# Contracting 192 channels as 128 and 64 rows with row tiles on TensorE, in a four-layer image block

## Chip, cores and metric

One Trainium2 chip, all 8 cores; each computes one 16 x 16 image of 192 channels, and no core waits for another. The metric is the device time of the slowest core in microseconds. All arithmetic is float32.

## What is computed

Four layers, one after the other, on x of 256 tokens (16 x 16) by 192 channels:

- L0 and L3: an attention block with a layer norm, windows of 14 x 14 (the image is padded to four windows, so one full window, two edges and a corner), 12 heads of 16 channels with relative positions, a projection, then a second norm and an MLP with 768 hidden channels.
- L1: a norm and a bottleneck of 12 hidden channels with a gate.
- L2: a Fourier transform over the image, two layers of block-diagonal complex weights, and the transform back.

```python
xn = layernorm(x) * g + b
qkv = windows(xn) @ qkv_w + qkv_b                # 192 -> 576
attn = softmax(q * HD**-0.5 @ k.T + rel_h + rel_w)
x = x + unwindow((attn @ v) @ proj_w + proj_b)
xn2 = layernorm(x) * g2 + b2
x = x + gelu(xn2 @ mlp_w1 + mlp_b1) @ mlp_w2 + mlp_b2   # 192 -> 768 -> 192
# L1
h = layernorm(x) @ W1 + b1                        # 192 -> 12
x = x + (h * sigmoid(1.702 * h)) @ W2 + b2
```

## The kernel before

Each engine runs one instruction stream that is written out by hand, and semaphores order them. PSUM is one tensor `ps` of 8 banks of 512 columns. TensorE contracts over partitions. The 192 channels are therefore cut into two chunks of CH = 96: `xnT` (the normed tokens with channels on partitions), `x_win` (the same in window order), `w_qkv`, the MLP's `w1` and the L1 weights all have 96 rows and two chunks k. Each product of 192 channels is two calls, k = 0 and k = 1, in one bank. A float32 call is two instructions on TensorE, each with a weight load of its own; a transpose is one.

A norm (class Norm, five of them: N1 and N2 of L0 and L3, and one in L1): DVE normalises each of the two token tiles into `x_n` (L224), TensorE transposes it in two calls of 96 channels (L230) into two banks, and when both tiles are done ACT and DVE evict one bank each into `xnT`, with gain and bias (L236, L241). Between, TensorE runs products of an idle operand (`keep_warm`, L167) whose result nobody reads. TensorE then waits for both evictions.

The front of an attention block on TensorE (`front_pe`): Q in two halves of 96 outputs and the first half of K (`project_half`, L434); 32 products for the relative positions (L450), four at a time in column tiles of 32, which wait for Q's evictions by ACT (`q_saved`, L821); the second half of K (L434); V of the full window (L460), which waits for the window copies of POOL; the relative positions turned by products with the identity (`turned`, L483); V of the three small windows (L470) in three column tiles. Then the scores start (L516), with ACT's copies of the turned positions into `q_img` (L838) ahead of them. DVE writes the relative positions' second part, masks, the second K half and the values (L709 to L721), and the border values (L738).

The MLP (`mlp_pe`): six hidden chunks f of 128; each first-layer product (L655) is two calls, ACT's gelu evicts it from one of three banks to `hT` (L863), and from f = 2 on the second-layer products of f - 2 for both token tiles (L648) stand between. DVE adds each tile's result to `x_res` (L806) and, in L0, takes the statistics for the next norm.

All weights are loaded by SP's queue: for L0 at the start, for the rest from 40 us on. The relative positions' loads wait until their tile is zeroed.

## Time and profile before

| | |
|---|---|
| median of 3 runs | 137.29 us (137.29 to 137.42) |
| the profiled execution | 137.28 us |
| its span, slowest core (all: 134.1 to 135.5) | 135.5 us |
| PE (matmul) busy | 128.3 us, 95% |
| PEld (weight load) busy | 105.8 us, 78% |
| ACT / DVE / POOL busy | 78.3 / 73.1 / 23.4 us |
| chain that ended last | PE 82%, DVE 14% |

The span runs from the first to the last instruction of a core. PE is TensorE's matmuls, PEld its weight loads, which overlap. In a timeline each row is a run of like instructions on one engine: start in us, length in us, engine, line, operation, tiles and shapes, and how many. `96*128 96x256` is weights of 96 rows and 128 columns and a moving operand of 96 rows and 256 columns. The lengths hold each instruction's latency, so rows of PE overlap; the pace is the distance from start to start.

### The profile page before, as it was taken

What the parts mean: (1) busy time and instruction counts of PE and PEld (TensorE: products, weight loads), DVE (VectorE), ACT (ScalarE), POOL (GpSimd) and SP (SyncE); (2) the same over time, 40 slices, a digit from 0 to 9 for tenths busy, and PEclk for the clock granted to TensorE, in tenths of its full rate; (3) what the DMA queues carried; (4) which work ended last, traced back from release to release, by engine and by line L of the source; (5) the groups of instructions that cost most, each with busy time, mean ns of one, the idle gap of its engine ahead of it and who ended that gap; (6) DMA issues with size and microseconds to landing.
All of it is one profiled execution on the core that took longest, in us unless ns stands there. A gap on an engine that the chain in (4) does not pass through costs nothing.

```text
span 135.5 us, 3426 instructions; the slowest of 8 cores (134.1 to 135.5 us)
## 1 busy us (share of the span) xinstructions
PE 128.3 (95%) x1344; PEld 105.8 (78%) x1344; DVE 73.1 (54%) x239; ACT 78.3 (58%) x235; POOL 23.4 (17%) x52
## 2 busy tenths in 40 slices
PE   6999999999999979998999999999989999998992
PEld 6987977576868869996778897888766767787991
DVE  6511867997877570044301471558898797473002
ACT  4557088599669337261526018639689696816420
POOL 8026400100000059307200003600010000003000
PEclk9999999999999999999999999999999999999999
DMA  4659940000007860398100000000000000000001
GB/s 93 144 91 105 219 126 9 5 0 0 5 0 139 209 189 15 63 192 230 37 0 5 0 0 0 5 0 5 0 7 0 0 5 0 5 0 0 5 0 58
DMA packets 5544, 6.66 MB, mean 49 GB/s; under 512 B 552, under 2 KB 4264, under 8 KB 5528
## 3 DMA queue, kind: packets, MB, share of 16 engines
q1 hardware_dynamic: 5384, 6.34, 21.9%
q8 instruction: 11, 0.18, 0.5%
q10 hardware_dynamic: 144, 0.10, 0.3%
q14 instruction: 5, 0.04, 0.1%
HBM read 6.24 MB, written 0.20 MB: 47 GB/s over the span
## 4 chain that ended last, share of the span: by engine, by line
PE 82%; DVE 14%; issue 1%; POOL 1%; POOLq 0%
PE ps L167 12%; PE ps L542 10%; PE ps L516 10%; PE ps L655 8%; PE ps L434 6%; PE ps L483 6%; PE ps L648 5%; PE ps L562 4%; PE ps L595 3%; DVE neg_max L772 2%; PE ps L527 2%; DVE probs L778 2%; DVE q_img L731 2%; DVE x_n L224 2%; PE ps L450 2%; PE ps L460 2%
## 5 line engine op out<-in xcount | busy, mean ns | idle before, releaser
L853 ACT ACTIVATE probs<-ps,neg_max 112x196 f32<-112x196 f32 (+1 forms) x62 | 26.2, 438 | 9.1 <-DVE neg_max L772 8.8
L167 PE MATMUL ps<-idle_operand 128*128 128x128 f32 x166 | 24.2, 301 | 1.1 <-DVE idle_operand L1157 1.1
L167 PEld LDWEIGHTS ps<-idle_operand 128*128 128x128 f32 x166 | 22.7, 215 | 1.7 <-DVE idle_operand L1157 1.1
L772 DVE TENSOR_REDUCE neg_max<-ps 112x2 f32<-112x392 f32 (+2 forms) x32 | 17.4, 549 | 5.1 <-PE ps L516 2.9
L516 PE MATMUL ps<-L_k_win,q_img 124*112 124x196 f32 x96 | 19.8, 335 | 0.4 <-issue 0.4
L542 PE MATMUL ps<-constants_and_vectors,probs 112*98 112x112 f32 (+1 forms) x124 | 18.1, 270 | 1.1 <-DVE probs L778 1.1
L542 PEld LDWEIGHTS ps<-constants_and_vectors,probs 112*98 112x98 f32 (+1 forms) x124 | 11.8, 127 | 7.3 <-DVE probs L778 4.7
L778 DVE TENSOR_SCALAR probs<-probs,inv 112x196 f32<-112x196 f32 (+1 forms) x62 | 17.0, 316 | 0.1
L516 PEld LDWEIGHTS ps<-L_k_win,q_img 124*112 124x112 f32 x96 | 14.8, 176 | 2.4 <-issue 2.4
L853 ACT ACTIVATION_READ_ACCUMULATOR probs<-ps,neg_max 112x1 f32 (+1 forms) x62 | 13.3, 215 | 0.0
L359 ACT COPY probsT<-ps 98x448 f32<-98x448 f32 (+1 forms) x24 | 13.2, 556 | 0.2
L177 ACT ACT_TABLE_LOAD x9 | 11.5, 1283 | 1.3 <-PEq L1226 1.2
L655 PE MATMUL ps<-xnT,L_w 96*128 96x256 f32 x48 | 11.8, 382 | 0.0
L806 DVE TENSOR_TENSOR x_res<-x_res,ps 128x192 f32<-128x192 f32 x4 | 1.4, 349 | 17.9 <-PE ps L648 17.9
L863 ACT ACTIVATE hT<-ps,constants_and_vectors 128x256 f32<-128x256 f32 x12 | 5.7, 472 | 7.4 <-PE ps L655 7.4
L420 POOL TENSOR_TENSOR x_res<-x_res,vectors_along_channels 128x192 f32<-128x192 f32 x4 | 2.4, 590 | 43.9 <-DVE x_n L224 43.9
L655 PEld LDWEIGHTS ps<-xnT,L_w 96*128 96x128 f32 x48 | 8.8, 190 | 1.2 <-ACT xnT L236 0.3
L205 ACT ACTIVATE L_ln_std<-L_ln_moments,epsilon 128x1 f32<-128x1 f32 x8 | 2.4, 295 | 11.8 <-DVE L_ln_moments L200 11.8
L648 PE MATMUL ps<-L_w,hT 128*128 128x192 f32 x48 | 9.1, 326 | 0.0
L648 PEld LDWEIGHTS ps<-L_w,hT 128*128 128x128 f32 x48 | 8.3, 190 | 0.4
L838 ACT COPY q_img<-ps 28x512 f32<-28x512 f32 x8 | 4.6, 576 | 6.8 <-PE ps L483 6.6
L236 ACT ACTIVATE xnT<-ps,constants_and_vectors 96x256 f32<-96x256 f32 x5 | 2.8, 561 | 9.1 <-PE ps L230 9.1
(108 smaller groups left out, 185.9 us busy)
## 6 DMA issues: line engine op xcount, KB each, us to landing
L_w<-in_L_conv_mlp_w SPq DMA_DIRECT2D x4, 576.0 KB, 8.6
L_w_qkv<-in_L_conv_qkv_w SPq DMA_DIRECT2D x2, 432.0 KB, 6.6
L_w_proj<-in_L_proj SPq DMA_DIRECT2D x2, 288.0 KB, 6.5
vectors_along_channels<-in_along SPq DMA_DIRECT2D x1, 384.0 KB, 5.0
L_k_win<-in_key_onehot SPq DMA_DIRECT2D x4, 85.8 KB
L_rel_pos<-in_L_rel_pos SPq DMA_DIRECT2D x12, 24.5 KB, 2.2
dft<-in_dft SPq DMA_DIRECT2D x1, 288.0 KB, 5.8
idft<-in_idft SPq DMA_DIRECT2D x1, 288.0 KB, 6.6
```

The costliest lines, as they stand in the source:

```text
L167: nc.tensor.matmul(ps[:, bank, 0:128], idle[:, :], idle[:, :], start=True, stop=True)
L177: nc.scalar.activation(unused[:, n:n + 1], epsilon[:, 0:1], function)
L359: copy(dst, PT[u][:, 0:cols]).then_inc(pt_saved[by_vector(u)], 1)
L434: mm = nc.tensor.matmul(ps[0:CH, bank, 0:TOK], w_qkv[:, k, at:at + CH], xnT[:, k, :], start=k == 0, stop=k == 1)
L483: mm = nc.tensor.matmul(dst, rel_tok[m][:, b, heads, :].rearrange("p e k -> p (e k)"), ident, start=m == 0 and b == 0, stop=m == 1 and b = ...
L516: mm = nc.tensor.matmul(S[bank][0:QHALF, t, :], q_img[:, n, QHALF * t:QHALF * t + QHALF], k_win[:, n // HH, 0, :], start=True, stop=True, ...
L542: mm = nc.tensor.transpose(PT[u][:, at:at + q], probs[0:q, u % RING, t, HALF * k:HALF * k + HALF], start[0:q, 0:q])
L648: return nc.tensor.matmul(ps[:, Y_BANKS[t], 0:C], hT[:, f, 128 * t:128 * t + 128], w2[:, f, :], start=f == 0, stop=f == FT - 1)
L655: mm = nc.tensor.matmul(ps[:, H_BANKS[f % 3], 0:TOK], w1[:, k, 128 * f:128 * f + 128], xnT[:, k, :], start=k == 0, stop=k == 1)
L772: nc.vector.tensor_reduce(neg_max[0:q, s % RING, 0:n], S[s % 3][0:q, 0:n, :], AXX, ALU.max, negate=True).then_inc(max_done, 1)
L778: nm = nc.vector.tensor_scalar(probs[0:q, p % RING, t, :], probs[0:q, p % RING, t, :], inv[0:q, p % RING, t:t + 1], None, ALU.mult)
L853: ex = nc.scalar.activation(probs[0:q, s % RING, t, :], S[s % 3][0:q, t, :], ACT.Exp, bias=neg_max[0:q, s % RING, t:t + 1], accum_out=sums ...
```

## The change

- The channels are cut into chunks of 128 and REST = 64 rows. `xnT` and `x_win` have 128 partitions; in the second chunk of `xnT` the 64 rest channels stand twice, in rows 0 to 63 and 64 to 127.
- The transposes: one call for channels 0 to 127, and two products of the last 64 channels with the identity, which put them into partitions 0 to 63 and 64 to 127 of the other bank.
- Q and K: for both halves g the 128-row product first, then both 64-row products, half 0 from rows 0 to 63 and half 1 from rows 64 to 127 (`rest_rows`), into two banks. The second K half moves ahead of the relative positions. Q and K signal once per pair.
- V and L1 take rows 0 to 63 for their second chunk.
- The MLP: the six first-layer chunks in three pairs in the same way, in four banks instead of three, and all of them ahead of the second layer; then all six second-layer products of token tile 0, then those of tile 1.
- Weights are laid out for this on the host; the qkv weights are loaded by two DMAs instead of one.

```diff
@@ transposes_pe
-                for c in range(2):
-                    mm = nc.tensor.transpose(ps[0:CH, self.banks[c], 128 * t:128 * t + 128],
-                                             x_n[:, t, c * CH:(c + 1) * CH], ident)
+                at = slice(128 * t, 128 * t + 128)
+                nc.tensor.transpose(ps[:, self.banks[0], at], x_n[:, t, 0:128], ident)
+                for n in range(2):
+                    mm = nc.tensor.matmul(ps[rest_rows(n), self.banks[1], at], x_n[:, t, 128:C], ident,
+                                          start=True, stop=True, skip_group_check=True)
@@ attention_block
-            P_BANKS, H_BANKS, Y_BANKS, IDLE_BANK = (6, 7), (1, 2, 3), (4, 5), 2
+            P_BANKS, H_BANKS, Y_BANKS, IDLE_BANK = (6, 7), (1, 2, 3, 0), (4, 5), 2
-            qkv_loads = [(w_qkv[:, :, :], a[f"{L}_conv_qkv_w"].rearrange("(k p) n -> p k n", p=CH))]
+            qkv_loads = [(w_qkv[:, 0:4 * C], a[f"{L}_qkv"]), (w_qkv[0:REST, 4 * C:], a[f"{L}_v_rest"])]
@@ front_pe
+            def chunk_rows(k):
+                return slice(0, 128 if k == 0 else REST)
+
+            def v_weights(k):
+                return w_qkv[chunk_rows(k), 2 * C:3 * C] if k == 0 else w_qkv[chunk_rows(k), 4 * C:]
...
-                def project_half(bank, at):
-                    for k in range(2):
-                        mm = nc.tensor.matmul(ps[0:CH, bank, 0:TOK], w_qkv[:, k, at:at + CH], xnT[:, k, :],
-                                              start=k == 0, stop=k == 1)
+                def project(banks, at, at_rest):
+                    for g in range(HALVES):
+                        nc.tensor.matmul(ps[0:CH, banks[g], 0:TOK], w_qkv[:, at + g * CH:at + g * CH + CH], xnT[:, 0, :],
+                                         start=True, stop=False)
+                    for g in range(HALVES):
+                        rows = rest_rows(g)
+                        mm = nc.tensor.matmul(ps[0:CH, banks[g], 0:TOK], w_qkv[rows, at_rest:at_rest + CH],
+                                              xnT[rows, 1, :], start=False, stop=True)
                     return mm
-                for g in range(HALVES):
-                    project_half(Q_BANKS[g], g * CH).then_inc(q_product, 1)
-                project_half(K_BANKS[0], C).then_inc(k_product, 1)
+                project(Q_BANKS, 0, 3 * C).then_inc(q_product, 1)
+                project(K_BANKS, C, 3 * C + CH).then_inc(k_product, 1)
                 pe.wait_ge(rel_loaded, 16 * len(rel_loads))
...
-                project_half(K_BANKS[1], C + CH).then_inc(k_product, 1)
...
-                                              x_win[:, k, HALF * t:HALF * t + HALF], w_qkv[:, k, 2 * C:],
+                                              x_win[chunk_rows(k), k, HALF * t:HALF * t + HALF], v_weights(k),
...
-                        mm = nc.tensor.matmul(ps[p:p + REAL[w], V_BANKS[1], 0:C], x_win[:, k, at:at + REAL[w]],
-                                              w_qkv[:, k, 2 * C:], start=k == 0, stop=k == 1, skip_group_check=True)
+                        mm = nc.tensor.matmul(ps[p:p + REAL[w], V_BANKS[1], 0:C], x_win[chunk_rows(k), k, at:at + REAL[w]],
+                                              v_weights(k), start=k == 0, stop=k == 1, skip_group_check=True)
@@ mlp_pe
-                for f in range(FT):
-                    if f >= 3:
-                        pe.wait_ge(h_saved, f - 2)
-                    for k in range(2):
-                        mm = nc.tensor.matmul(ps[:, H_BANKS[f % 3], 0:TOK], w1[:, k, 128 * f:128 * f + 128],
-                                              xnT[:, k, :], start=k == 0, stop=k == 1)
-                    mm.then_inc(h_product, 1)
-                    if f >= 2:
-                        pe.wait_ge(h_saved, f - 1)
-                        for t in range(TILES):
-                            second_product(f - 2, t)
-
-                for t in range(TILES):
-                    for f in (FT - 2, FT - 1):
+                for pair in range(FT // 2):
+                    if pair == 2:
+                        pe.wait_ge(h_saved, 2)
+                    for n in range(2):
+                        f = 2 * pair + n
+                        nc.tensor.matmul(ps[:, H_BANKS[f % 4], 0:TOK], w1[:, 128 * f:128 * f + 128], xnT[:, 0, :],
+                                         start=True, stop=False)
+                    for n in range(2):
+                        rows, at = rest_rows(n), MLP + 128 * pair
+                        mm = nc.tensor.matmul(ps[:, H_BANKS[(2 * pair + n) % 4], 0:TOK], w1[rows, at:at + 128],
+                                              xnT[rows, 1, :], start=False, stop=True)
+                    mm.then_inc(h_product, 2)
+                for t in range(TILES):
+                    for f in range(FT):
                         pe.wait_ge(h_saved, f + 1)
                         mm = second_product(f, t)
                     mm.then_inc(y_product, 1)
@@ bottleneck
-                    mm = nc.tensor.matmul(ps[0:HID, H_BANK, 0:TOK], w1[:, k, :], xnT[:, k, :], start=k == 0, stop=k == 1)
+                    rows = slice(0, 128 if k == 0 else REST)
+                    mm = nc.tensor.matmul(ps[0:HID, H_BANK, 0:TOK], w1[rows, k, :], xnT[rows, k, :],
+                                          start=k == 0, stop=k == 1)
```

## Rows read from the trace of the kernel before

**Rows 1.** The page: chain that ended last by engine, and one group of instructions.
```profile
PE 82%; DVE 14%; issue 1%; POOL 1%; POOLq 0%
...
L863 ACT ACTIVATE hT<-ps,constants_and_vectors 128x256 f32<-128x256 f32 x12 | 5.7, 472 | 7.4 <-PE ps L655 7.4
```

**Rows 2.** Timeline of PE, front of L0: start us, us, operation, count.
```profile
7.55 0.60 PE L230 MATMUL ps<-constants_and_vectors,x_n 128*96 128x128 f32 x4
7.99 0.83 PE L167 MATMUL ps<-idle_operand 128*128 128x128 f32 x6
8.91 2.80 PE L434 MATMUL ps<-xnT,L_w_qkv 96*96 96x256 f32 x12
11.64 1.37 PE L450 MATMUL ps<-L_rel_pos,qT 96*32 96x84 f32 x64
12.95 1.10 PE L434 MATMUL ps<-xnT,L_w_qkv 96*96 96x256 f32 x4
13.89 1.46 PE L460 MATMUL ps<-L_w_qkv,x_win 96*98 96x192 f32 x8
15.19 1.06 PE L483 MATMUL ps<-constants_and_vectors,rel_by_token_rows 128*128 128x128 f32 x8
16.08 1.06 PE L483 MATMUL ps<-constants_and_vectors,rel_by_token_cols 128*128 128x128 f32 x8
...
17.89 2.21 PE L516 MATMUL ps<-L_k_win,q_img 124*112 124x196 f32 x12
20.04 1.09 PE L483 MATMUL ps<-constants_and_vectors,rel_by_token_rows 128*64 128x128 f32 x8
21.05 0.75 PE L516 MATMUL ps<-L_k_win,q_img 124*112 124x196 f32 x3
```

**Rows 3.** Timeline of all engines, front of L0: SP's queue, ACT and DVE.
```profile
3.48 3.82 SPq L172 DMA_DIRECT2D L_rel_pos<-in_L_rel_pos  x6
...
10.89 0.47 ACT L821 ACTIVATE qT<-ps,constants_and_vectors 96x256 f32<-96x256 f32 x1 [0.26 <-PE ps L434]
...
15.92 0.54 DVE L721 TENSOR_TENSOR L_v_win<-ps,vectors_along_channels 98x384 f32<-98x384 f32 x1
...
17.17 2.38 ACT L838 COPY q_img<-ps 28x512 f32<-28x512 f32 x4 [3.31 <-PE ps L483]
...
17.97 1.07 DVE L738 TENSOR_TENSOR L_v_win<-ps,vectors_along_channels 28x192 f32<-28x192 f32 x3 [1.51 <-PE ps L470]
```

**Rows 4.** Timeline of PE, the bottleneck L1 and what follows it.
```profile
62.66 0.71 PE L230 MATMUL ps<-constants_and_vectors,x_n 128*96 128x128 f32 x4 [0.54 <-DVE x_n L224]
63.21 1.06 PE L167 MATMUL ps<-idle_operand 128*128 128x128 f32 x8
64.19 1.03 PE L914 MATMUL ps<-xnT,L_weights 96*12 96x256 f32 x4
65.16 1.38 PE L167 MATMUL ps<-idle_operand 128*128 128x128 f32 x10
66.47 0.91 PE L919 MATMUL ps<-L_weights,L_hid 12*128 12x192 f32 x4
67.31 0.94 PE L167 MATMUL ps<-idle_operand 128*128 128x128 f32 x6
68.08 0.41 PE L989 MATMUL ps<-dft,x_res 128*96 128x288 f32 x1
```

**Rows 5.** Timeline of all engines, second norm of L0.
```profile
49.45 0.42 PE L230 MATMUL ps<-constants_and_vectors,x_n 128*96 128x128 f32 x2 [0.43 <-DVE x_n L224]
...
49.91 0.56 ACT L236 ACTIVATE xnT<-ps,constants_and_vectors 96x256 f32<-96x256 f32 x1 [1.50 <-PE ps L230]
```

**Rows 6.** Timeline of PE, MLP of L0: its first and last products' neighbours.
```profile
50.56 2.83 PE L655 MATMUL ps<-xnT,L_w 96*128 96x256 f32 x12
...
59.73 2.39 PE L167 MATMUL ps<-idle_operand 128*128 128x128 f32 x20
```

**Rows 7.** Timeline of all engines, end of the MLP of L0.
```profile
60.16 0.34 DVE L806 TENSOR_TENSOR x_res<-x_res,ps 128x192 f32<-128x192 f32 x1
```

More of the change, by code:

```diff
@@ L116, in build @@
         x_n = sb("x_n", [128, TILES, C])
-        xnT = sb("xnT", [CH, 2, TOK])
+        xnT = sb("xnT", [128, 2, TOK])
         hT = sb("hT", [128, FT, TOK])
@@ L235, in save_act @@
                 act.wait_ge(ln_transposed, self.base + TILES)
-                nc.scalar.activation(xnT[:, 0, :], ps[0:CH, self.banks[0], 0:TOK], ACT.Identity,
+                nc.scalar.activation(xnT[:, 0, :], ps[:, self.banks[0], 0:TOK], ACT.Identity,
                                      scale=vector(self.gain, 0), bias=vector(self.bias, 0)).then_inc(ln_saved[0], 1)
@@ L240, in save_dve @@
                 dve.wait_ge(ln_transposed, self.base + TILES)
-                nc.vector.tensor_scalar(xnT[:, 1, :], ps[0:CH, self.banks[1], 0:TOK], vector(self.gain, 1),
+                nc.vector.tensor_scalar(xnT[:, 1, :], ps[:, self.banks[1], 0:TOK], vector(self.gain, 1),
                                         vector(self.bias, 1), ALU.mult, ALU.add).then_inc(ln_saved[1], 1)
@@ L862, in mlp_act @@
                     act.wait_ge(h_product, f + 1)
-                    nc.scalar.activation(hT[:, f, :], ps[:, H_BANKS[f % 3], 0:TOK], ACT.Gelu, bias=b1[:, f:f + 1]
+                    nc.scalar.activation(hT[:, f, :], ps[:, H_BANKS[f % 4], 0:TOK], ACT.Gelu, bias=b1[:, f:f + 1]
                                          ).then_inc(h_saved, 1)
@@ L1171, in pairs, with by_chunk @@
     return v.reshape(-1, 2, CH).transpose(2, 1, 0).reshape(CH, -1)
+def by_chunk(v):
+    v = np.asarray(v, np.float32).reshape(C, -1)
+    return np.stack([v[0:128], np.concatenate([v[128:], v[128:]])], 1).reshape(128, -1)
 def rows_of(v, rows=128):
@@ L1188, in layout @@
     for L in ("L0", "L3"):
-        for k in ("qkv_w", "mlp_w1", "mlp_w2"):
-            shared[f"{L}_conv_{k}"] = a[f"{L}_conv_{k}"]
+        shared[f"{L}_conv_mlp_w2"] = a[f"{L}_conv_mlp_w2"]
+        qkv, w1 = a[f"{L}_conv_qkv_w"], a[f"{L}_conv_mlp_w1"]
+        rest = qkv[128:].reshape(REST, 3, 2, CH)[:, 0:2].transpose(2, 0, 1, 3).reshape(128, C)
+        shared[f"{L}_qkv"], shared[f"{L}_v_rest"] = np.concatenate([qkv[0:128], rest], 1), qkv[128:, 2 * C:]
+        rest = w1[128:].reshape(REST, FT // 2, 2, 128).transpose(2, 0, 1, 3).reshape(128, MLP // 2)
+        shared[f"{L}_w1"] = np.concatenate([w1[0:128], rest], 1)
         shared[f"{L}_rel_pos"] = np.stack([a[f"{L}_conv_rel_pos_{m}"][at].transpose(2, 0, 1).reshape(HD, WS * WS)
@@ L1213, in layout @@
     a["L2_biases"] = np.stack([a[f"L2_conv_b{n}"].reshape(2, CH, 2) for n in (1, 2)]).transpose(2, 0, 1, 3)
-    a["vectors"] = np.concatenate([pairs(columns[n]) for n in VECTORS], 1)
+    a["vectors"] = np.concatenate([rows_of(pairs(columns[n])) if n[3:] in ("q_b", "k_b") else by_chunk(columns[n])
+                                   for n in VECTORS], 1)
     a["ident"], a["head_mask"] = np.eye(128, dtype=np.float32), mask
```

29 lines of the change are left out of this document (16 added, 13 removed).

## The prediction, made before the changed kernel was seen

> **What bounds the kernel now.** I read the page first: the chain of work that ended last lies on TensorE (PE) for 82% of the span [rows 1]. So what counts is how long PE's own stream of instructions takes. The other engines matter only where PE waits. The next view is PE's timeline, read from start to start: the durations overlap, because a matmul's latency is longer than its pace. In the front of the first block [rows 2], between 7.55 and 21.05 us, each group starts when the one before it has been streamed. Two other rows show what the front's end hangs on: ACT's copies of the turned relative positions start right behind PE's turns (17.17 us), and DVE's border values (L738) start behind PE's L470, at 17.97 [rows 3]. The block L3 repeats all this with the same distances.
>
> **Paces from these rows.** Each float32 product is two instructions. An instruction over 128 columns takes 0.111 us (15.19 to 16.08, 8 instructions), one over 192 columns 0.163 (13.89 to 15.19, 8), one over 256 columns 0.215 (12.95 to 13.89 is 0.94 for 4, of which 0.08 is the first weight load) [rows 2]. The single-pass transposes of L230 take 0.11 each (7.55 to 7.99, 4) [rows 2]. L450 runs four column tiles at once: 64 instructions in 1.31 us are 0.020 each, where 84 columns at the pace above would take 0.071 [rows 2]. So float32 instructions of different column tiles run together.
>
> **What a change of tile shape costs.** This is the price that decides, and [rows 4] show it. L167 with full 128x128 weights goes before L914 with 12 columns: 8 instructions need 0.89, the next group starts 0.98 later, so 0.09 is a drain. L914 needs 4 x 0.215 = 0.86 and 0.97 pass: 0.09 of drain and 0.01 of load. L167 x10 takes 1.31 where the pace gives 1.11: 0.20, again 0.09 of drain behind it and 0.11 for a first weight load that nothing hides. L919 has 12 rows, the only small contraction in the kernel: 4 x 0.163 = 0.65, but 0.84 pass, again 0.19. The last L167 x6 takes 0.77 against 0.67: only the exposed load, as the next group has the full shape too. So each change of shape costs 0.09 and then a weight load of its own length: 0.11 for 128 columns, 0.08 for 96, 0.05 for 64, 0.03 for 32. Products of 64 columns fit it: L483 from 20.04 to 21.05 is 8 x 0.107 + 0.05 + 0.09 [rows 2].
>
> **The transposes (five norms).** Before, a token tile had two transposes of 96 channels: 0.22. Now it has one of 128 (0.11), then two matmuls against the identity with 64 weight columns in the two column halves: two passes together, 2 x 0.107, behind a switch of 0.09 + 0.05. The next full shape pays 0.09 + 0.11. For N1 both tiles are ready when PE gets there: 0.11 + 0.36 + 0.31 + 0.36 = 1.14 for 0.44, so the eviction to xnT is 0.70 later. The keep-warm products of L167 pay 0.20 more but have 0.25 us to spare ahead of L434 (7.99 + 6 x 0.111 is 8.66, the products start at 8.91) [rows 2]: +0.70, in both blocks. For N2 the first tile's part lies in PE's wait for the second; the second's was 0.26 (49.45 to 49.71) and becomes 0.11 + 0.11 + 0.36 = 0.58, with ACT's eviction behind it [rows 5]: +0.32, twice. In L1 both tiles come close together (62.66 to 63.21), the stream ends 0.69 later, and here the keep-warm products set the start of L914 (63.21 + 0.89 + 0.09 is 64.19, its start) [rows 4]: 0.69 + 0.20 = +0.89. L914 is now 128 and 64 rows, one switch more: +0.10. Evictions over 128 partitions instead of 96 I cost at nothing: their length follows the columns. Sum of the norms: 1.40 + 0.64 + 0.99 = +3.03.
>
> **The front (twice).** Q and K were 8 calls of two instructions, 6 ahead of the relative positions and 2 behind. Now each pair of outputs takes 4 full instructions (0.86) and 4 of 64 rows. If the two row tiles run together, as the column tiles do, these last 2 x 0.215 = 0.43 instead of 0.86. No row shows two row tiles; the bounds are 0.43 and 0.86, and I take 0.43, since L450 is the nearest row. Three switches to 96 columns come in (Q full to rest, rest to K full, full to rest): 3 x 0.17 = 0.52; the switch ahead of L450 was there. So the stretch ahead of L450 grows from 2.59 to 3.10, though it holds the whole of K, and the 0.86 of the late K half go. q_saved came at 11.36 and PE was ready at 11.55 [rows 2, 3]; now Q ends some 0.7 later, relative to its start, and its evictions are done 0.6 ahead of PE, so no wait appears. V now alternates 128, 64, 128, 64 rows: three switches to 98 columns, 3 x 0.175 = 0.52, and one back to full ahead of L483: 0.20. L470 changes rows once: 0.12. Sum: 0.52 - 0.86 + 0.52 + 0.20 + 0.12 = +0.50. Of the last 0.12 half is covered, because the first score product waits for ACT's copy (17.17 + 0.6) slightly longer than for L470. DVE's masks, key half and values end at 15.92 + 0.54 = 16.46 [rows 3], move with L450 by 0.5 at most, and stay ahead of the scores at 17.89 [rows 2], which move too. I take +0.45: +0.90 for both. The second qkv load is one more issue on SP (0.43); it lies in the time before 3.48, until which SP waits for the zeroing of the relative positions' tile [rows 3].
>
> **The MLP (twice).** Before: 24 instructions at 0.215 and 24 at 0.163 plus the first load give 9.15, and the rows give 9.17 (50.56 to 59.73) [rows 6]. So the interleaving costs PE no wait that could be won. Now three pairs at 0.86 + 0.43 = 3.87, and six switches to 128 columns at 0.20 = 1.20: 5.07 for 5.16, that is -0.10, or -0.20 for both. Waits: pair three needs gelu 2. At 0.47 each [rows 1], behind a pair that is done 1.6 after the start and an eviction latency of 0.16, gelu 2 ends at 2.75; PE gets there at 3.3. Gelu 6 ends at 6.1; it is first used at 5.1 + 10 x 0.163 = 6.7. No stall. Token tile 0 now ends six products before tile 1, so DVE's add and statistics of tile 0 are done when tile 1 comes. Before, the second L806 started at 60.16 though its product was there at 59.73 + 0.20 [rows 7]: -0.23, in L0 only, where the next norm hangs on it.
>
> **Sum.** 3.03 + 0.90 - 0.20 - 0.23 = +3.50. The profiled execution took 137.28 (span 135.5), the median of the runs is 137.29: 140.8.
>
> **The rivals.**
> (a) The weight loads of two row tiles don't run side by side. The column tiles' do. Then ten groups pay a load more, 6 x 0.11 + 4 x 0.08 = +0.96: 141.7. The Trainium skill, TensorE: Matmul & The Clock Gate, Part 3, puts tiles about 4 ns apart, whichever way they are cut; by it the forecast's own case holds, and no row here has row tiles.
> (b) Row tiles don't overlap at all, since both write the same partitions of PSUM, in two banks: ten groups at 0.43 more, +4.3: 145.1.
> (c) A lone product of 64 rows runs in the full shape, without a switch. V loses 0.52 + 0.20, L470 0.12, twice, L914 0.10: -1.8, 139.0. L919 speaks against it: it stands alone, with 12 rows, and pays.
> (d) Faster than before: a tile of 64 rows needs no drain, and its load is hidden in the product before it. The place is every border between 128 and 64 rows; then the front loses 0.52 + 0.52 + 0.20 + 0.12 = 1.36 and the MLP 1.20, twice, and L914 0.10: -5.2, 135.6. It decides from the point where such a border costs less than a third of what it does in the sum, 0.07 instead of 0.20 at 128 columns (3.5 of the 5.2 must go). L919's two borders speak against it; for it, only that its tile has 32 rows and not 64. The Trainium skill, TensorEngine Tiling (Array Packing), Theoretical Speedup, promises up to 2x for dimensions of 64 or less; with that alone, and no price on borders, the result is this case's.
>
> **How the numbers follow.** Sum as worked out 0.55, with 0.5 us either way for the covers. (a) 0.16, (b) 0.08, (c) 0.08, (d) 0.13. The range from the sum down to (c) and up over (a) holds 0.79 of it: 138.8 to 142.5. A difference of 0.2% is about what a measurement can tell from none. Slower: everything but (d), less a little for errors of the sum; faster 0.13, same 0.02, slower 0.85.
>
> **What would show it.** In PE's timeline of the changed kernel: the Q pair's four 64-row instructions within some 0.6 us start to start, the next full group behind a gap of 0.09 and its second instruction 0.30 rather than 0.22 later; L450 starting 3.1 to 3.2 us after the first Q product; five L230 groups some 0.3 to 0.7 longer; the MLP's twelve first-layer products in about 5.1 us; the scores 1.15 us later than 17.89. The forecast is wrong if the 64-row groups start with no gap (then d), if they take 0.86 plus a switch (then b), or if the clock granted to PE falls.

## The result and the profile after

The changed kernel takes 140.88 us (median of 4 runs, 140.30 to 140.97), the kernel before 137.29 (137.20 to 137.42): a ratio of 1.025, 95% interval 1.0238 to 1.0266. It is slower by 2.5%. The profiled execution took 140.97 us; 140.8 was predicted, in a range of 138.8 to 142.5. Every ratio in this document leaves out executions that are over 1.5% above the fastest of their kernel or that have one die at a lower clock, so it can differ from the quotient of the medians, which take in all executions.

Lines have moved by 5 and then by 13 to 17: before's L167, L230, L434, L450, L460, L483, L516, L655, L648, L914, L863 are now L172, L235 and L237, L447 and L451 (128 and 64 rows), L466, L475, L498, L531, L671 and L675 (128 and 64 rows), L663, L930, L878.

The page of the changed kernel, beside [rows 1]:

```profile
span 139.2 us, 3488 instructions; the slowest of 8 cores (137.8 to 139.2 us)
...
PE 132.6 (95%) x1374; PEld 101.2 (73%) x1374; DVE 73.5 (53%) x239; ACT 77.8 (56%) x235; POOL 23.3 (17%) x52
...
PE 83%; DVE 13%; issue 1%; POOL 1%; POOLq 0%
```

PE still sets the end, and it is busy for 4.3 us more, although the attention, 61 us of its stream in both blocks, did not change. The clock granted is full on all cores (1.000), so the time is not the clock's.

PE's timeline of the changed kernel in the front of L0, slowest core, beside [rows 2]:

```profile
9.42 1.07 PE L447 MATMUL ps<-xnT,L_w_qkv 128*96 128x256 f32 x4
10.42 0.68 PE L451 MATMUL ps<-xnT,L_w_qkv 64*96 64x256 f32 x4
11.03 1.10 PE L447 MATMUL ps<-xnT,L_w_qkv 128*96 128x256 f32 x4
12.06 0.68 PE L451 MATMUL ps<-xnT,L_w_qkv 64*96 64x256 f32 x4
12.67 1.37 PE L466 MATMUL ps<-L_rel_pos,qT 96*32 96x84 f32 x64
13.97 2.05 PE L475 MATMUL ps<-L_w_qkv,x_win 128*98 128x192 f32 x8
15.96 1.16 PE L498 MATMUL ps<-constants_and_vectors,rel_by_token_rows 128*128 128x128 f32 x8
...
17.94 0.96 PE L485 MATMUL ps<-L_w_qkv,x_win 128*28 128x192 f32 x12
18.83 2.24 PE L531 MATMUL ps<-L_k_win,q_img 124*112 124x196 f32 x12
```

Four full Q instructions at 0.215 would be 0.86; 1.00 passes (9.42 to 10.42). The four of 64 rows pass in 0.61 (10.42 to 11.03), less than the 0.86 that four in a row would need, plus borders. So the row tiles do run together, and every change between 128 and 64 rows is paid for. From the first Q product to L466 it is 3.25 us (predicted 3.1 to 3.2); V takes 1.99 (13.97 to 15.96) where before it took 1.30.

PE's timeline of the same core at L1, beside [rows 4]:

```profile
64.08 0.33 PE L235 MATMUL ps<-constants_and_vectors,x_n 128*128 128x128 f32 x1 [0.32 <-DVE x_n L229]
64.34 0.44 PE L237 MATMUL ps<-constants_and_vectors,x_n 128*64 128x128 f32 x4
64.72 0.33 PE L235 MATMUL ps<-constants_and_vectors,x_n 128*128 128x128 f32 x1
64.97 0.44 PE L237 MATMUL ps<-constants_and_vectors,x_n 128*64 128x128 f32 x4
65.34 1.16 PE L172 MATMUL ps<-idle_operand 128*128 128x128 f32 x8
66.43 1.13 PE L930 MATMUL ps<-xnT,L_weights 128*12 128x256 f32 x4
67.49 1.38 PE L172 MATMUL ps<-idle_operand 128*128 128x128 f32 x10
```

From the first transpose to L930 it is 2.35 us, for 1.53 before; L930 itself takes 1.06 for 0.97.

**The ledger.** Cores begin their first transpose at different times (6.1 to 7.7 us, when x is there), and from there on their timelines agree to some hundredths. So I compare distances: from the start of the first transpose in L0 to the end of the core's span. Before, it is 127.93 to 127.96 us on all eight cores. After, it is 131.28 to 131.32 on five cores (0, 2, 4, 5, 6), and 131.81, 131.52 and 131.82 on cores 1, 3 and 7. By stretch, start to start, as seen on the five:

| stretch | predicted | measured |
|---|---|---|
| N1, twice | 2 x 0.70 | 2 x 0.69 |
| N2, twice | 2 x 0.32 | 2 x 0.30 |
| L1's norm; L914 | 0.89 + 0.10 | 0.81 + 0.10 |
| front, Q to scores, twice | 2 x 0.45 | 2 x 0.43 |
| attention, twice | 0 | 2 x 0.05 |
| MLP, twice | 2 x -0.10 | 2 x -0.12 |
| end of L0's MLP to L1 | -0.23 | -0.22 |
| sum | +3.50 | +3.36 (131.30 - 127.94) |

The rows are rounded and add up to 3.39. The medians are 3.59 apart, 0.23 more than the distances. At least a part of this is a wait that three cores have and the others don't: in the profiled execution the slowest core, 1, has it, and its 139.2 us are 0.3 above core 5, the longest without it (138.9). PE's timeline of core 3 of the changed kernel, at the first layer of L0's MLP:

```profile
50.67 0.94 PE L172 MATMUL ps<-idle_operand 128*128 128x128 f32 x6
51.71 1.02 PE L671 MATMUL ps<-xnT,L_w 128*128 128x256 f32 x4
```

and the same two rows of core 0:

```profile
50.67 0.94 PE L172 MATMUL ps<-idle_operand 128*128 128x128 f32 x6
51.45 1.10 PE L671 MATMUL ps<-xnT,L_w 128*128 128x256 f32 x4
```

Both arrive at the same time; core 3 starts the MLP 0.26 later, core 1 0.56 and core 7 0.58. Their MLP is then 0.07 shorter, so that 0.2 to 0.5 us stay in the distance. On core 1 the profile calls the wait "issue", time in which it shows no semaphore that PE waits for:

```profile
52.39 1.02 PE L671 MATMUL ps<-xnT,L_w 128*128 128x256 f32 x4 [0.39 <-issue]
```

The DMA view of core 3 from 44 to 48.2 us (queue, packets, MB, share of the 16 engines):

```profile
q1 hardware_dynamic: 363, 0.47, 88.7%
```

and that of core 0 in the same window:

```profile
q1 hardware_dynamic: 1001, 0.99, 90.1%
q8 instruction: 1, 0.02, 1.5%
```

Queue q8 carries instructions, 16 KB at a time. On the five clean cores one such fetch lands in this window. On cores 1, 3 and 7, where the weight loads moved only 0.46 to 0.58 MB for 0.76 to 0.99 elsewhere, it comes after 48.2. This is a correlation, and became the second question for the runs.

### The profile page after: what moved, and what is told of

Its sections match the earlier page's. It is cut to its first block, busy times and chain, and to the rows that moved or that the text cites. A ratio compares the mean times of both kernels' runs of the same rounds, so it can differ in the third digit from the quotient of the medians.

```text
span 139.2 us, 3488 instructions; the slowest of 8 cores (137.8 to 139.2 us)
## 1 busy us (share of the span) xinstructions
PE 132.6 (95%) x1374; PEld 101.2 (73%) x1374; DVE 73.5 (53%) x239; ACT 77.8 (56%) x235; POOL 23.3 (17%) x52
## 4 chain that ended last, share of the span: by engine, by line
PE 83%; DVE 13%; issue 1%; POOL 1%; POOLq 0%
PE ps L172 12%; PE ps L557 10%; PE ps L531 9%; PE ps L663 6%; PE ps L498 6%; PE ps L671 4%; PE ps L577 3%; PE ps L610 3%; PE ps L447 3%; PE ps L475 3%; PE ps L675 3%; DVE neg_max L787 2%; PE ps L542 2%; PE ps L237 2%; DVE probs L793 2%; DVE q_img L746 2%
## 5 line engine op out<-in xcount | busy, mean ns | idle before, releaser
L172 PE MATMUL ps<-idle_operand 128*128 128x128 f32 x166 | 24.5, 303 | 1.1 <-DVE idle_operand L1174 1.1
L172 PEld LDWEIGHTS ps<-idle_operand 128*128 128x128 f32 x166 | 22.5, 214 | 2.6 <-issue 1.5
L531 PE MATMUL ps<-L_k_win,q_img 124*112 124x196 f32 x96 | 19.9, 336 | 0.3 <-issue 0.3
L531 PEld LDWEIGHTS ps<-L_k_win,q_img 124*112 124x112 f32 x96 | 14.8, 176 | 2.3 <-issue 2.3
L243 ACT ACTIVATE xnT<-ps,constants_and_vectors 128x256 f32<-128x256 f32 x5 | 2.8, 566 | 13.8 <-PE ps L237 13.8
L663 PE MATMUL ps<-L_w,hT 128*128 128x192 f32 x48 | 8.3, 330 | 0.0
L663 PEld LDWEIGHTS ps<-L_w,hT 128*128 128x128 f32 x48 | 7.7, 190 | 0.7 <-issue 0.7
L878 ACT ACTIVATE hT<-ps,constants_and_vectors 128x256 f32<-128x256 f32 x12 | 5.0, 471 | 4.6 <-PE ps L675 4.6
L671 PE MATMUL ps<-xnT,L_w 128*128 128x256 f32 x24 | 6.6, 399 | 0.4 <-issue 0.4
L248 DVE TENSOR_SCALAR xnT<-ps,constants_and_vectors 128x256 f32<-128x256 f32 x5 | 2.7, 544 | 7.5 <-PE ps L237 7.5
```

What stands on the lines that cost most here:

```text
L172: nc.tensor.matmul(ps[:, bank, 0:128], idle[:, :], idle[:, :], start=True, stop=True)
L531: mm = nc.tensor.matmul(S[bank][0:QHALF, t, :], q_img[:, n, QHALF * t:QHALF * t + QHALF], k_win[:, n // HH, 0, :], start=True, stop=True, ...
L663: return nc.tensor.matmul(ps[:, Y_BANKS[t], 0:C], hT[:, f, 128 * t:128 * t + 128], w2[:, f, :], start=f == 0, stop=f == FT - 1)
L671: nc.tensor.matmul(ps[:, H_BANKS[f % 4], 0:TOK], w1[:, 128 * f:128 * f + 128], xnT[:, 0, :], start=True, stop=False)
L878: nc.scalar.activation(hT[:, f, :], ps[:, H_BANKS[f % 4], 0:TOK], ACT.Gelu, bias=b1[:, f:f + 1]).then_inc(h_saved, 1)
```

## The experiments

Two questions. First: is the time lost at the borders between tile shapes, and do the row tiles overlap (the sum's theory, against rivals (a), (b) and (d))? Second: what are the waits of single cores? Distances are again from the first transpose to the core's end.

**1. Both 64-row products in one row tile.** The same count, shapes and borders without the overlap. The second product of each pair multiplies with the first one's weights, so the kernel leaves out the second outputs of Q, K and the hidden chunks.

```diff
@@ project
-                        rows = rest_rows(g)
+                        rows = rest_rows(0)
@@ mlp_pe
-                        rows, at = rest_rows(n), MLP + 128 * pair
+                        rows, at = rest_rows(0), MLP + 128 * pair
```

> The changed kernel, with both 64-row products of each pair in rows 0 to 63 (weights and moving operand), so that nothing of a pair can run side by side; the second one multiplies with the first one's rest weights, so Q, K and the hidden chunks of the second outputs are not the reference's. Shapes, counts and borders stay. Theory (row tiles run together, as two instructions of 256 columns in 0.43 us for a pair): each of the ten pairs takes 0.86 instead of 0.43, +4.3 us, about 145.2 against 140.9. Rival (the pair gains little because the weight loads follow each other): ten times 0.43 less a load of about 0.1, +3.3 us. Rival (no overlap): no change, 140.9.

144.93 us (144.61 to 145.25), ratio 1.0554 (1.0535 to 1.0572), for about 145.2 expected. The distance grows by 4.24 to 135.54 on five cores (the other three have the wait ahead of L0's MLP, too): 0.85 in each front and 1.27 in each MLP, against ten groups at 0.43. PE's timeline of this kernel:

```profile
10.72 1.10 PE L451 MATMUL ps<-xnT,L_w_qkv 64*96 64x256 f32 x4
11.75 1.10 PE L447 MATMUL ps<-xnT,L_w_qkv 128*96 128x256 f32 x4
```

The 64-row group takes 1.03 instead of 0.61. In the changed kernel the two tiles' instructions start at 10.424 and 10.431, and their weight loads at 10.422 and 10.429. So products and loads run side by side, 7 ns apart; rivals (a) and (b) fall. The Trainium skill, TensorE: Matmul & The Clock Gate, Part 3, puts tiles some 4 ns apart; the trace agrees in kind.

**2. Only the order of the MLP**, in the kernel before: all first-layer products, then token tile 0, then tile 1, over four banks.

```diff
@@ mlp_pe (kernel before)
                 for f in range(FT):
-                    if f >= 3:
-                        pe.wait_ge(h_saved, f - 2)
+                    if f == 4:
+                        pe.wait_ge(h_saved, 2)
...
-                    if f >= 2:
-                        pe.wait_ge(h_saved, f - 1)
-                        for t in range(TILES):
-                            second_product(f - 2, t)
                 for t in range(TILES):
-                    for f in (FT - 2, FT - 1):
+                    for f in range(FT):
```

> The kernel before, with chunks of 96 rows everywhere, and only the MLP's order of the change: four hidden banks, all first-layer products first, then the second layer by token tile. Theory: no border is added and no wait comes in, so TensorE's MLP keeps its 9.17 us; only the second DVE add of L0 comes 0.23 us earlier relative to the products: 137.07 against 137.29, within a tenth. Rival (the order is what costs the changed kernel: gelu falls behind and TensorE waits): the MLP grows by 0.3 us or more in each block, 137.7 or more.

137.05 us beside 137.32 for the kernel before, ratio 0.998 (0.9969 to 0.999). The MLP's products take 9.16 (9.17 before), and the stretch behind them is 0.21 shorter: the distance is 127.68 to 127.72. The reordering is worth 0.25 us, 0.21 of it from the tail of L0's MLP, and costs nothing. No core waits ahead of the MLP.

**3. Fewer borders in the norms.** N1's transposes grouped by shape (both tiles' 128 columns, then all 64-column ones), and L1 back in two chunks of 96 channels. N2 stays as it was.

```diff
@@ front_pe
-                for t in range(TILES):
-                    N1.transposes_pe(pe, t)
+                N1.transposes_grouped_pe(pe)
@@ class Norm
+            def transposes_grouped_pe(self, pe):
+                for t in range(TILES):
+                    pe.wait_ge(ln_normalised, self.base + t + 1)
+                    nc.tensor.transpose(ps[:, self.banks[0], 128 * t:128 * t + 128], x_n[:, t, 0:128], ident)
+                for t in range(TILES):
+                    for n in range(2):
+                        mm = nc.tensor.matmul(ps[rest_rows(n), self.banks[1], 128 * t:128 * t + 128],
+                                              x_n[:, t, 128:C], ident, ...)
+                    mm.then_inc(ln_transposed, 1)
@@ bottleneck (its norm, its weights and the gain and bias in chunks of 96)
-                    rows = slice(0, 128 if k == 0 else REST)
+                    rows = slice(0, CH)
```

> The changed kernel with fewer borders in the transposes: in N1 of both blocks both 128-channel transposes first and then the four 64-column products (one round of borders instead of two), and L1 back on two chunks of 96 rows with its old transposes and product. Theory (a border costs 0.09 us and the next weight load, a round trip to 64 columns and back 0.35): N1 0.35 less in each block, L1 0.91 less: -1.6 us, 139.3 against 140.9. Rival (the borders are cheap and the two-pass products with the identity are what costs): N1 unchanged, since it issues the same instructions, and L1 alone gives at most 0.4: 140.5.

139.47 us, ratio 1.0159 (1.0144 to 1.0174). The distance falls by 1.4 on the six cores without the wait ahead of L0's MLP, where 1.6 was expected. L1 gives back its 0.91, N1 of L0 0.30 for 0.35, but N1 of L3 only 0.19: there the second token tile's `x_n` ends at 80.84 us on VectorE, when PE has begun the first transpose at 80.73 (core 0), and grouping puts more of PE's work behind that wait. So a border removed from a stretch in which PE waits anyway is not worth its price.

**4. The front regrouped.** All eight 128-row instructions of Q and K together, then V's 128 rows, the 64 rows of Q and K, V's 64 rows; on VectorE the keys and values move ahead of the columns of the relative positions.

```diff
@@ front_pe
-                project(Q_BANKS, 0, 3 * C).then_inc(q_product, 1)
-                project(K_BANKS, C, 3 * C + CH).then_inc(k_product, 1)
+                full(Q_BANKS, 0)
+                full(K_BANKS, C)
+                pe.wait_ge(x_by_window, WINDOWS)
+                values(0)
+                rest(Q_BANKS, 3 * C).then_inc(q_product, 1)
+                rest(K_BANKS, 3 * C + CH).then_inc(k_product, 1)
+                values(1).then_inc(v_product, 1)
...
```

> The changed kernel with the front's products grouped by shape: Q, K and V with 128 rows, then the 64-row pairs of Q and of K and V's 64 rows, then the relative positions; V in bank 7, and DVE saves keys and values ahead of the relative positions' second part. Five borders fewer per block (7 become 2 from Q to the turns). Theory (a border costs 0.09 us and the next weight load): the turns start 5.5 us after Q's start and not 6.54, of which 0.1 goes to a wait for ACT's copy; -0.95 per block, 139.0 against 140.9. Rival (the borders are hidden elsewhere and Q's later end makes TensorE wait for q_saved by as much): 140.5 or more.

139.22 us, ratio 1.0145 (1.0127 to 1.0162), for 139.0 expected. In L3 the front takes 8.44 instead of 9.40 us on all cores. In L0 it takes 8.43 on four cores, and 8.56 to 9.85 on four, with PE waiting for VectorE's copy of the columns, 1.17 us on core 0. Run 8 shows the same wait with its cause.

**5. The MLP's first layer in two groups:** twelve full instructions into six banks, then all twelve of 64 rows. The second layer takes its chunks in another order, so that it doesn't wait for the last gelus.

```diff
@@ mlp_pe
+                for f in range(FT):
+                    nc.tensor.matmul(ps[:, H_BANKS[f], 0:TOK], w1[:, 128 * f:128 * f + 128], xnT[:, 0, :],
+                                     start=True, stop=False)
                 for pair in range(FT // 2):
-                    if pair == 2:
-                        pe.wait_ge(h_saved, 2)
-                    for n in range(2):
-                        f = 2 * pair + n
-                        nc.tensor.matmul(ps[:, H_BANKS[f % 4], 0:TOK], w1[:, 128 * f:128 * f + 128], xnT[:, 0, :],
-                                         start=True, stop=False)
...
```

> The changed kernel with the MLP's first layer in two groups: all six 128-row products, then all three 64-row pairs, in six banks; the second layer takes chunks 0 to 3 of token tile 0, 0 and 1 of tile 1, 4 and 5 of tile 0, then the rest. Four borders fewer per block. Theory: the first layer takes 4.26 us and not 5.04, no wait for gelu: -0.8 per block, 139.3 against 140.9. Rival (gelu, which can start only behind the first pair, 2.0 us later than in the changed kernel, becomes the bound): TensorE waits in the second layer and half or more of it is gone, 140.1 or more.

139.66 us (138.44 to 140.67), ratio 1.0147 (1.0086 to 1.0208): the executions lie so far apart that their times don't decide between the 139.3 expected and the rival's 140.1. In the profiled one four of eight cores have the wait ahead of L0's MLP, 0.27 to 1.7 us. PE's timeline of core 1, which doesn't:

```profile
51.17 2.82 PE L667 MATMUL ps<-xnT,L_w 128*128 128x256 f32 x12
53.92 1.57 PE L672 MATMUL ps<-xnT,L_w 64*128 64x256 f32 x12
```

The first layer takes 4.25 us for 5.05 (4.26 was expected), in both blocks, and the MLP as a whole is 0.80 shorter, so no gelu is late. This is the cleanest price of a border: four fewer save 0.80, so 0.20 each, and what remains is 18 x 0.215 = 3.87 and two borders at 0.19. Rival (d) needed less than 0.07; it falls.

**6. The second question: later qkv load.** L3's 432 KB of qkv weights behind the wait for the relative positions' tile, so that less lies in the queues at 45 to 50 us.

```diff
-                load(A3, "qkv")
                 sp.wait_ge(A3["rel_pos_zeroed"], 1)
-                for name in ("rel", "kv", "proj", "mlp"):
+                for name in ("qkv", "rel", "kv", "proj", "mlp"):
```

> The changed kernel with the load of L3's qkv weights (432 KB per core, two issues) moved behind the wait for L3's zeroed tile, out of the stretch of 42 to 50 us. In the profile of the changed kernel three of eight cores wait 0.27 to 0.58 us more ahead of the first MLP product of L0, where nothing in the program holds them, and in these three the 16 KB fetch of instructions came at 49 us and not at 45. Theory (that fetch is stuck behind the weight loads): no core has this wait, the distance from the first transpose to the end is 131.3 us on all eight, the median falls by 0.1 to 0.3. Rival (the wait has another cause): some cores still have it, and the time stays at 140.9.

140.90 us, ratio 1.0261 (1.0246 to 1.0276): no change. Cores 1, 3 and 6 still wait 0.28, 0.31 and 0.25. This load alone is not it, and again the cores that wait are the ones whose fetch comes after 48.2 us (48.7 to 49.8).

**7. All loads of L1 to L3 much earlier,** so that the queues are empty at the MLP.

```diff
-                sp.wait_ge(A0["s_ready"], UNITS)
+                sp.wait_ge(A0["s_ready"], 4)
```

> The changed kernel with only the release of the bulk weight loads of L1 to L3 moved, from the last score group of L0 (41 us) to the 4th (22 us). With the qkv load moved behind, three of eight cores still waited 0.25 to 0.31 us ahead of L0's first MLP product, all with an instruction fetch that began at 48.7 us or later, and no core with an earlier one did. Theory (that fetch queues behind whatever weight loads are in flight): every core fetches at about 45 us, none waits, the distance from the first transpose to the end is 131.3 on all eight, the median 0.1 to 0.3 lower than 140.9. Rival (the fetch is late for another reason): some cores still fetch after 48.7 and wait, 140.9.

144.63 us (144.1 to 144.96), ratio 1.0535 (1.0505 to 1.0565). Half of the expectation held: no core waits at L0's MLP. But four microseconds came in elsewhere. PE's timeline of core 3, in L0's attention:

```profile
34.67 0.50 PE L542 MATMUL ps<-L_k_win,q_cols 124*32 124x196 f32 x3
37.47 0.36 PE L542 MATMUL ps<-L_k_win,q_cols 124*32 124x196 f32 x3 [2.30 <-issue]
```

and the windows of the same core (busy us of PE, PEld, DVE, ACT, POOL, granted clock, DMA share, GB/s):

```profile
32.00:34.00 2.00, 2.00 (x37) 1.14 (x30) 1.13 (x5) 2.00 (x10) 0.00 (x0) 1.00 0.95 290
34.00:36.00 2.00, 1.17 (x39) 0.66 (x39) 1.42 (x5) 0.93 (x4) 0.00 (x0) 1.00 0.41 113
36.00:38.00 2.00, 0.53 (x11) 0.45 (x12) 0.00 (x0) 0.00 (x0) 0.00 (x0) 0.96 0.03 5
38.00:40.00 2.00, 2.00 (x13) 1.39 (x7) 1.30 (x5) 0.70 (x3) 0.00 (x0) 0.50 0.00 0
40.00:42.00 2.00, 2.00 (x11) 1.81 (x11) 1.00 (x5) 1.12 (x6) 0.00 (x0) 0.68 0.00 0
```

The loads fill the DMA engines to 0.95 until 34. Core 3's fetch from q8, which in the changed kernel begins at 29.85 us with no weight load in flight, begins at 35.12 here, takes 1.04, and PE goes on at 37.47. PE, ACT and DVE all stand; after the pause the granted clock is 0.50, the lower of its two levels, for two microseconds and more. The distance is 131.3 on the three cores whose fetch comes by 31.3, and 132.7 to 135.6 on the other five, where it comes at 33.3 to 35.1. The wait follows the loads when they are moved, to the next fetch that they cover. The same loads in the kernel with all groupings (runs 3 to 5 together) gave 126.35 to 130.9 by core:

> The changes of e3, e5 and e6 together, and all bulk weight loads released by the 4th score group of L0 and not the last (18 us earlier). Theory: the savings add up, -1.4, -1.9 and -1.6 from 131.3 between the first transpose and the end: 126.4, where the kernel before has 127.9; 135.8 us, faster than both. Rival (with borders gone another engine sets the pace of the front or the MLP): 137.3 or more, no gain over the kernel before.

139.47 us (137.86 to 141.18), ratio 1.0123 (1.006 to 1.0187), for 135.8 expected. The savings of runs 3 to 5 add up on two cores (126.35 and 126.42). The others lose them in two places: up to 3.9 us in the attention, as above, and on five cores 0.4 to 0.7 us in the front of L0, by the wait of run 8.

**8. All groupings, loads as in the changed kernel.** The kernel of the last run with `s_ready, UNITS` again.

> Takes together what was tried alone: the norm's transposes in two groups and L1 as it was before the change, the front's products with all 128-row ones first, and the MLP's in two groups; the weight loads of L1 to L3 stay released where the changed kernel has them, after the last scores of L0's attention. Theory: the price of a change of tile shape is paid per change, so the savings add up: first transpose to end 126.35 us on cores that wait for no instruction fetch (131.3 in the changed kernel, 127.95 before), which is 135.7 on the clock of the run medians, under the kernel before by 1.2%; one to three cores may still wait 0.2 to 0.6 us ahead of L0's MLP because their fetch lies behind the weight loads, so 135.7 to 136.3. Rival: what is saved on TensorE is handed to VectorE and ScalarE (they are late at the gelus and ahead of the scores), then 137.3 or more.

136.76 us beside 137.33 for the kernel before, ratio 0.9974 (0.9945 to 1.0003): less than expected, 135.7 to 136.3. Core 3 reaches 126.39. Cores 4 to 7 wait 0.25 to 0.31 for the MLP, and cores 0, 1, 2 and 6 lose 1.0 to 1.7 in the front of L0 (core 7: 0.35). VectorE's timeline of core 2 shows why:

```profile
15.13 0.56 DVE L750 TENSOR_TENSOR L_v_win<-ps,vectors_along_channels 98x384 f32<-98x384 f32 x1 [2.56 <-DMA vectors_along_channels<-in_along]
15.60 0.50 DVE L758 COPY rel_by_token_cols<-ps 128x336 f32<-128x336 f32 x1
```

and the row of PE that waits for it:

```profile
16.16 1.16 PE L522 MATMUL ps<-constants_and_vectors,rel_by_token_cols 128*128 128x128 f32 x8 [1.47 <-DVE rel_by_token_cols L758]
```

The values need V's bias, a load issued at 8.36 us. In the kernel before they stood last on VectorE and came after it; I moved them forward for PE's sake, and PE now waited 1.47 us behind them. It is the same wait that run 4 had on some cores.

The waits at the MLP also correct the reading of the fetch's time: cores 4, 5 and 7 wait with a fetch at 47.1 to 47.6, while core 6 of the changed kernel had one at 47.3 and didn't. It is the distance to the core's own stream that counts. In all profiles of the changed kernel and of those built on it, every core whose q8 fetch was over less than 0.3 us ahead of the first transpose of L0's second norm, or after it, waits (22 of them); of those with an earlier one, a single core does, by 0.15. But PE starts the MLP only 1.2 to 2.8 us behind the end of the fetch, so something between the two is not seen.

**9. The loads moved late, in one block:** released by the last product of the MLP's first layer instead of by the last scores.

```diff
-                sp.wait_ge(A0["s_ready"], UNITS)
+                sp.wait_ge(A0["h_product"], FT)
```

> The kernel of the run beside it, with one edit more: the weight loads of L1 to L3 are released by the last product of the first layer of L0's MLP (about 55 us) instead of by the last scores of L0's attention (about 42 us). Theory: TensorE's instruction fetches ahead of the MLP, at 45 to 50 us, then meet empty queues, so no core waits ahead of L0's MLP (0.974 us from the last transpose to its first product on all eight), and 135.7 us. Price in its place: L1's weights land 5 to 8 us after the release, at 60 to 63 us, and are wanted at 64; the Fourier matrices are wanted at 68; the loads then run until about 70, where the fetch at 73 is near. If one of these is late, a wait of 0.5 to 2 us shows in L1 or L2, 136.2 to 137.7. Rival: the waits of single cores have nothing to do with the loads, then they stay as in the run beside it.

147.71 us, ratio 1.0777 (1.0739 to 1.0815), far outside what I expected. The waits at the MLP were gone on all eight cores (0.974 us each), but the block holds the second bias of L0, which the residual needs, and L2's weights, which POOL negates. POOL's and DVE's timelines of core 0:

```profile
58.53 1.14 POOL L445 TENSOR_TENSOR x_res<-x_res,vectors_along_channels 128x192 f32<-128x192 f32 x2 [32.61 <-DMA vectors_along_channels<-in_along]
...
65.25 0.72 POOL L225 TENSOR_TENSOR L_ln_rstd<-L_ln_std,exponent 128x2 f32<-128x2 f32 x1
...
66.00 0.67 DVE L230 TENSOR_SCALAR x_n<-x_res,L_ln_moments,L_ln_rstd 128x192 f32<-128x192 f32 x2 [4.32 <-POOL L_ln_rstd L225]
```

In run 8 the same core's addition ran at 48.4 and 49.2. Here DVE's second add of the residual comes 1.8 us later behind PE's last product than in run 8. The larger part comes behind it: POOL works in order, and the factor of L1's norm (L225) stands behind what slid with the bias, two fills, the negation of L2's weights (1.2 us, on core 4 behind a wait of 2.8 us for their load) and the border values. DVE waits 4.32 for it, where it waited 0.91 in run 8. In sum PE's wait for the norm is 5.6 to 10.6 us longer than in run 8, and the windows of core 0 show the clock at its lower level behind that pause:

```profile
66.00:68.00 2.00, 1.56 (x8) 1.49 (x9) 1.11 (x3) 0.44 (x1) 1.54 (x3) 0.50 0.60 141
68.00:70.00 2.00, 2.00 (x9) 1.21 (x9) 0.10 (x1) 0.12 (x1) 0.89 (x2) 0.50 0.98 347
```

**10. V's bias early.** Run 8's kernel with the 96 KB issued at about 2.7 us, in SP's wait ahead of the relative positions.

```diff
+                sp.dma_start(along[:, 0:1, :], a["along"][0:1].partition_broadcast(128)).then_inc(along_loaded[0], 16)
                 sp.wait_ge(A0["rel_pos_zeroed"], 1)
                 load(A0, "rel")
                 load(A0, "kv")
-                sp.dma_start(along[:, 0:1, :], a["along"][0:1].partition_broadcast(128)).then_inc(along_loaded[0], 16)
```

> The kernel with everything in groups, with one load moved: the channel vectors of L0 (96 KB) are issued at about 2.7 us, in SyncE's wait ahead of the relative positions, instead of at 8.4 us behind them. In the run before it, VectorE stood 1.8 to 2.6 us for this load on cores 0, 1, 2 and 6 (it was wanted at 13.3 us, landed at 15.1), and the columns' copy behind it held TensorE for up to 1.5 us. Theory: all cores now take 8.43 us from the first projection to the scores of L0; first transpose to end is 126.35 us, or 126.65 on cores that still wait 0.3 us for a fetch ahead of L0's MLP: 135.7 to 136.0 us, ratio 0.988 to 0.991. Price that could come instead: the 96 KB delay the projection weights, wanted at 9 us, by up to 0.5 us. Rival: if a wait in the front stays with the load early, its cause is another, and the time stays near 136.8.

136.07 us beside 137.31, ratio 0.9919 (0.9899 to 0.9938), at the upper end of what was expected. All fronts take 8.43; the distance is 126.36 to 126.61, and only cores 1 and 3 still wait, 0.28 and 0.31, for the MLP.

**11. And the bulk late, without the bias.** Run 10's kernel; L3's vectors, L0's bias and L1's weights stay where they were, L2's and L3's weights (3.2 MB) wait for the MLP's first layer, and POOL's negation stands behind L1's bias and the factor of L1's norm.

```diff
                 load(B, "weights")
+                sp.wait_ge(A0["h_product"], FT)
                 load(F, "weights")
@@ gpsimd
-                F["negate_pool"](pool)
                 A3["ones_pool"](pool)
                 A3["fill_values_pool"](pool)
                 B["pool"](pool)
+                F["negate_pool"](pool)
```

> The kernel beside it, with the bulk of the loads moved as well: the channel vectors of L3 and L0's second bias (384 KB, which L0's residual waits for) and L1's weights stay released by L0's last scores; L2's and L3's weights (3.2 MB) are released by the last product of L0's first MLP layer, about 54 us, and GpSimd's negation of L2's weights is moved behind L1's bias. Theory: TensorE's fetches at 45 to 50 us then meet 0.5 MB of loads at most, all cores take 0.974 us ahead of L0's MLP, 126.35 us from first transpose to end on all eight, 135.7 us. With the loads of L2 landing at 60 to 62 us and its negation (1.2 us) starting at about 64.4 it is ready at 65.6 to 66, wanted at 67. If it is late, up to 1 us shows between L1 and L2, 136.7. If waits for fetches have another cause than the loads, 0.3 us on some cores stays.

135.77 us (135.51 to 135.83) beside 137.31, ratio 0.9892 (0.9876 to 0.9907), for 135.7 expected. All eight cores take 0.974 ahead of the MLP, and the distance is 126.35 to 126.47. Its page and PE's timeline:

```profile
span 133.7 us, 3476 instructions; the slowest of 8 cores (132.4 to 133.7 us)
...
PE 127.4 (95%) x1368; PEld 102.5 (77%) x1368; DVE 74.0 (55%) x239; ACT 77.3 (58%) x235; POOL 23.4 (17%) x52
```

```profile
9.02 1.94 PE L464 MATMUL ps<-xnT,L_w_qkv 128*96 128x256 f32 x8
10.79 0.81 PE L476 MATMUL ps<-L_w_qkv,x_win 128*98 128x192 f32 x4
11.54 1.11 PE L470 MATMUL ps<-xnT,L_w_qkv 64*96 64x256 f32 x8
12.48 0.81 PE L476 MATMUL ps<-L_w_qkv,x_win 64*98 64x192 f32 x4
...
50.47 2.82 PE L691 MATMUL ps<-xnT,L_w 128*128 128x256 f32 x12
53.22 1.57 PE L696 MATMUL ps<-xnT,L_w 64*128 64x256 f32 x12
```

Between the first Q product and the turns stand three borders now instead of nine, and the front is 0.97 us shorter (8.43 for 9.40). The DMA view of core 0 from 48.7 to 52 us has one fetch and no weight load:

```profile
q8 instruction: 1, 0.02, 2.1%
```

This is the fastest kernel of the study, 1.1% under the kernel before and 3.6% under the changed one (135.77 / 140.88). Not all of the 1.1% is the contraction: of the 1.6 us between the distances (127.94 and 126.36), 0.25 is the MLP's order (run 2), and L1 is back at chunks of 96. The moved loads alone can hardly have sped up the kernel before, whose distance is 127.93 to 127.96 on all eight cores, without a stray wait; that was not run.

## Why the prediction was right, and where it was off

- **What bounds it, and the price of a border.** Right. PE's stream sets the end before and after, and a change of tile shape costs a drain and the next weight load. Run 5 measures 0.20 for 128 columns; and behind the Q pair the second full instruction starts 0.29 after the first (11.32 and 11.03), 0.08 over the pace: the load that nothing hides. A price read at products of 12 columns and 12 rows held for 64 rows. The Trainium skill, TensorEngine Tiling (Array Packing), Key Properties, says that changing the tiling mode drains TensorE; here that drain is 0.09 us.
- **The overlap.** Right: 0.43 per pair, shown by run 1, whose loss of 4.24 us was the price of rival (b).
- **The norms.** N1 and N2 within 0.02. L1 was taken too high: 0.89 for 0.81. In the rows, the idle products start 1.26 behind the first transpose for 0.55 before (+0.71), and L930 starts 1.09 behind them for 0.98 (+0.11). The border behind the last transposes costs its 0.20 in full: on core 0 the first idle product starts 0.20 behind the last pair, whose pace is 0.11, and the second 0.21 behind the first. Mis-sized is the 0.69 that it was put on top of: [rows 4] give L1's old transposes 0.55 (62.66 to 63.21), not the 0.44 of N1, and 1.14 + 0.20 - 0.55 is 0.79.
- **The front.** Right in sum, 0.43 for 0.45; the stretch to L466 grew by 0.52, as worked out, though from 2.73 to 3.25, as the 2.59 left out what the rows show (8.91 to 11.64). Two terms missed by as much, with opposite signs: the late K half gave back 0.94, not 0.86, and V with the turns behind it cost 0.79, not 0.72.
- **The MLP.** Right: -0.12 for -0.10, no wait for a gelu, and the tail's 0.22 for 0.23, which run 2 shows alone (0.21).
- **Attention.** It was taken as unchanged; it grew by 0.05 in each block. The cause is open.
- **The stray waits.** Missed. "The sum" had no term for them, and they put 0.2 to 0.5 us on the distance of three cores, the slowest among them. The forecast of 140.8 met 140.88 since the sum was 0.14 too high and this term was missing; that the two errors had opposite signs was luck.
- **Rivals.** (a), (b) and (d) fell as above; (a)'s own price adds up to 0.98, not 0.96. (c), no border for a lone 64-row product, falls by V: eight instructions that need 1.30 at their pace took 1.99.

What is shown and what is not: that the waits at the MLP and in the attention move with the weight loads is shown by runs 7, 9 and 11. That the late packet is q8's 16 KB instruction fetch for PE rests on its times in the traces and on the name "issue" of the wait; the trace doesn't say whose instructions a fetch brings, nor what PE does between the fetch's end and its next product. The kernel before and run 2 never had it, though on five of their sixteen cores the fetch is over only 0.6 to 2.1 us after the first transpose of L0's second norm (it begins at 47.1 to 48.7 us); why is open.

## What to carry to other kernels

Count borders between tile shapes before counting products: on this kernel a border to 128 columns costs 0.20 us, nearly a whole instruction over 256 columns. A pair of 64-row products saves 0.43 and its two borders cost 0.40, so the tiles pay when many products of one shape stand together. The change as made lost 2.5%; the same contraction in the attention blocks, sorted by shape and with some loads moved, wins 1.1%. And when a stream is reordered, ask of each operation that moves forward which load it needs, and of each load that moves which fetch it now covers and which engine's queue stands behind its first user.

## What the hardware did that I had not expected

- Two 64-row tiles start 7 ns apart, loads included, with outputs in the same partitions of two banks.
- Where a 16 KB instruction fetch comes late beside weight loads that fill the DMA engines to 0.9, TensorE stands for 0.15 to 2.6 us without any semaphore to show it.
- After such a pause of 2.6 us, at full clock before, the granted clock was 0.50 for two microseconds and 0.68 for the next two (run 7, core 3); on cores 1 and 2 of the same run, whose attention lost 1.7 and 1.4 us, it stayed full. After run 9's longer pause it was 0.50 from 66 to 70.
